# Two graph convolutions and a layer norm: the last chunk's second branch summed by column halves in two banks

### What does this kernel compute?

```python
def _cxin_conv(x, a, eps, W, b):
    ax = a @ x
    h = ax + (1.0 + eps[0]) * ax
    for i in range(3):
        h = relu(h @ W[i].T + b[i])
    return h

out1 = _cxin_conv(x, adj, eps1, W1, b1)      # branch 1
out2 = _cxin_conv(x2, adj, eps2, W2, b2)     # branch 2
y = x + concatenate((out1, out2), axis=1) @ Wm.T + bm
out = (y - mean(y)) / sqrt(var(y) + 1e-5)    # over the 128 features
```

### Which lines change?

In the last chunk branch 2 is summed in two banks (`sum_half`), columns 0 to 255 in one and 256 to 511 in the other, all 16 groups as matmuls of 256 columns. The six groups that are left behind branch 1's sum are first all added to half 0; those of half 1 follow, with branch 1's layers and two layers of half 0 among them. Each half has its own semaphores. The bias matmuls stand directly ahead of the layer that they belong to. x is added into the rows' banks by two matmuls of an identity with x's high and low parts, so the last chunk has no addition on VectorE, and statistics and normalising read PSUM. Half 0 is normalised by ScalarE, half 1 by VectorE. The norm of the chunk before the last stands ahead of branch 1's first split.

```diff
+        sum_half = [spare, acc[1]]
+        mlp2_half = [[mlp[1], spare], [turned, acc[0]], [spare2, mlp[1]]]
...
+            def accumulate_half(half, g):
+                if g == 0 and half == 1:
+                    pe.wait_ge(h_ready[1], (LAST - 1) * STAGES + 1)
+                s = g % RING
+                cols = columns(half)
+                bank = sum_half[half]
+                for u in range(GSLOTS):
+                    t = g * GSLOTS + u
+                    xh = x_hi[:, 1, t * D:(t + 1) * D]
+                    xl = x_lo[:, 1, t * D:(t + 1) * D]
+                    at = slice(u * COLS + cols.start, u * COLS + cols.stop)
+                    nc.tensor.matmul(bank[:, cols], xh, a_hi[:, s, at], start=(t == 0), stop=False)
+                    nc.tensor.matmul(bank[:, cols], xl, a_hi[:, s, at], start=False, stop=False)
+                    last = nc.tensor.matmul(bank[:, cols], xh, a_lo[:, s, at], start=False, stop=(t == T - 1))
+                return last
...
+            def half_layer(l, half):
+                cols = columns(half)
+                o = mlp2_half[l][half][:, cols]
+                k = LAYERS + l
+                pe.wait_ge(half_hi_ready[half], l + 1)
+                nc.tensor.matmul(o, w_hi[:, k, :], h_hi[:, 1, cols], start=False, stop=False)
+                nc.tensor.matmul(o, w_lo[:, k, :], h_hi[:, 1, cols], start=False, stop=False)
+                pe.wait_ge(half_lo_ready[half], l + 1)
+                nc.tensor.matmul(o, w_hi[:, k, :], h_lo[:, 1, cols], start=False,
+                                 stop=True).then_inc(half_layer_done[half], 1)
...
-            def rows_bias(half):
+            def rows_open(half):
+                cols = columns(half)
+                o = rows_half[half][:, cols]
                 for n, row in enumerate((row_hi, row_lo)):
-                    nc.tensor.matmul(rows_half[half][:, columns(half)], ones[:, 0:P], row[:, LAYERS * D:],
-                                     start=(n == 0), stop=False)
+                    nc.tensor.matmul(o, ones[:, 0:P], row[:, LAYERS * D:], start=(n == 0), stop=False)
+                x = slice(LAST * COLS + cols.start, LAST * COLS + cols.stop)
+                for part in (x_hi, x_lo):
+                    nc.tensor.matmul(o, ident_r[:, :], part[:, 0, x], start=False, stop=False)
...
                     while behind <= s - lags[s]:
-                        accumulate(1, c, behind).then_inc(group_used, 1)
+                        if c is LAST:
+                            accumulate_half(0, behind)
+                            accumulate_half(1, behind).then_inc(group_used, 1)
+                        else:
+                            accumulate(1, c, behind).then_inc(group_used, 1)
...
-            chunk(LAST, LAST - 1, LAST_LAGS, early_layers)
-            for l in range(2):
-                for half in range(2):
-                    bias_first(l, half)
-            for half in range(2):
-                layer(1, LAST, 0, half)
-            for half in range(2):
-                bias_first(2, half)
-            rows_bias(0)
-            pe.wait_ge(h_ready[0], count(LAST, STAGES, LAYERS, None))
-            rows_bias(1)
-            for half in range(2):
-                layer(1, LAST, 1, half)
-            rows_branch1(0, 0)
-            for half in range(2):
-                layer(1, LAST, 2, half)
-            rows_branch1(0, 1)
-            rows_branch2_high(0)
-            rows_branch2_low(0)
-            rows_branch1(1, 2)
-            rows_branch2_high(1)
-            rows_branch1(1, 3)
-            rows_branch2_low(1)
+            chunk(LAST, LAST - 1, LAST_LAGS)
+
+            accumulate_half(0, SPLIT)
+            accumulate_half(0, SPLIT + 1)
+            layer(0, LAST, 0)
+            for g in range(SPLIT + 2, GROUPS - 1):
+                accumulate_half(0, g)
+            accumulate_half(0, GROUPS - 1).then_inc(half_done[0], 1)
+            layer(0, LAST, 1)
+            accumulate_half(1, SPLIT)
+            accumulate_half(1, SPLIT + 1)
+            bias_first(0, 0)
+            half_layer(0, 0)
+            accumulate_half(1, SPLIT + 2)
+            layer(0, LAST, 2)
+            accumulate_half(1, SPLIT + 3)
+            bias_first(1, 0)
+            half_layer(1, 0)
+            accumulate_half(1, SPLIT + 4)
+            accumulate_half(1, SPLIT + 5).then_inc(half_done[1], 1)
+
+            bias_first(2, 0)
+            half_layer(2, 0)
+            bias_first(0, 1)
+            half_layer(0, 1)
+            bias_first(1, 1)
+            rows_open(0)
+            rows_branch1(0)
+            half_layer(1, 1)
+            rows_branch2(0)
+            bias_first(2, 1)
+            half_layer(2, 1)
+            rows_open(1)
+            rows_branch1(1)
+            rows_branch2(1)
...
+            def half_high(n, half):
+                cols = columns(half)
+                dst = h_hi[:, 1, cols]
+                if n == 0:
+                    act.wait_ge(half_done[half], 1)
+                    last = nc.scalar.activation(dst, sum_half[half][:, cols], ACT.Copy, scale=gain[:, 1:2])
                 else:
-                    cols = columns(half)
-                    nc.scalar.activation(h_hi[:, b, cols], mlp2_half[l][half][:, cols],
-                                         ACT.Relu).then_inc(half_hi_ready, 1)
+                    act.wait_ge(half_layer_done[half], n)
+                    last = nc.scalar.activation(dst, mlp2_half[n - 1][half][:, cols], ACT.Relu)
+                last.then_inc(half_hi_ready[half], 1)
+
+            def first_norm():
+                act.wait_ge(shift_ready, 1)
+                act.wait_ge(normed_free, LAST + 1)
+                for j in range(TILES)[tiles_of(0)]:
+                    cols = slice(j * D, (j + 1) * D)
+                    nc.scalar.activation(normed[:, cols], rows_half[0][:, cols], ACT.Identity, bias=shift[:, j:j + 1],
+                                         scale=scale[:, j:j + 1]).then_inc(first_norm_ready, 1)
...
+            for step in range(3):
+                norm_step(LAST - 1, step)
+            split_h(0, LAST, 0)
+            split_h(0, LAST, 1)
+            half_low(0, 0)
+            split_h(0, LAST, 2)
+            half_low(1, 0)
+            split_h(0, LAST, 3)
+            half_low(2, 0)
+            half_low(0, 1)
+            half_low(3, 0)
+            half_low(1, 1)
+            half_low(2, 1)
...
+            look(0)
+            half_low(3, 1)
+            invert(LAST, 0)
+            for k in range(3):
+                refine(LAST, k, 0)
+            dve.wait_ge(refined[2], LAST + 1)
+            first = tiles_of(0)
+            nc.vector.scalar_tensor_tensor(out=shift[:, first], in0=mv[:, first, 0], scalar=-1.0, in1=scale[:, first],
+                                           op0=ALU.mult, op1=ALU.mult).then_inc(shift_ready, 1)
+            look(1)
+            invert(LAST, 1)
+            for k in range(3):
                 refine(LAST, k, 1)
-                normalise(LAST, j, 0)
-            refine(LAST, 2, 1)
-            for j in second:
+            for j in range(TILES)[tiles_of(1)]:
                 normalise(LAST, j, 1)
```

More of the change, by code:

```diff
@@ L42 @@
 NORM_STEP = 13
-EARLY = (4, 2, 0)
+SPLIT = GROUPS - LAST_LAGS[-1]
 WARM = 8
-TAIL = ([(0, 0, None), (0, 1, None), (0, 2, None), (1, 0, None), (0, 3, None)]
-        + [(1, n, half) for n in range(1, STAGES) for half in range(2)])
 def columns(half):
@@ L63, in count @@
     return m * per_chunk + (n + 1 if half is None else 2 * n + half + 1)
-def half_hi_count(n, half):
-    return 1 if n == 0 else 2 * n + half
 def build(nc, x1, x2, adj, wts, bias_row, out):
@@ L97, in build @@
         ident = sb("ident", [P, P])
+        ident_r = sb("ident_r", [P, P], F32R)
         ln_eps = sb("ln_eps", [P, 1])
@@ L111, in build @@
         scale = sb("scale", [P, TILES])
+        shift = sb("shift", [P, TILES])
         normed = sb("normed", [P, COLS])
@@ L124, in build @@
         spare2 = pb("spare2")
-        mlp2_half = [[mlp[1], spare], [turned, acc[0]], [acc[1], spare2]]
+        sum_half = [spare, acc[1]]
+        mlp2_half = [[mlp[1], spare], [turned, acc[0]], [spare2, mlp[1]]]
         rows_half = [merged, mlp[0]]
@@ L152, in build @@
         ident_ready = sem("ident_ready")
+        ident_r_ready = sem("ident_r_ready")
         acc1_done = sem("acc1_done")
@@ L159, in build @@
         h_lo_ready = [sem(f"h_lo_ready{b}") for b in range(2)]
-        half_hi_ready = sem("half_hi_ready")
+        half_done = [sem(f"half{i}_done") for i in range(2)]
+        half_hi_ready = [sem(f"half{i}_hi_ready") for i in range(2)]
+        half_lo_ready = [sem(f"half{i}_lo_ready") for i in range(2)]
+        half_layer_done = [sem(f"half{i}_layer_done") for i in range(2)]
         merge_done = sem("merge_done")
@@ L170, in build @@
         refined = [sem(f"refined{k}") for k in range(3)]
+        shift_ready = sem("shift_ready")
         norm_ready = sem("norm_ready")
```

(184 more changed lines are left out.)

### Where does the old version spend its time?

One profiled execution on the slowest core, in us unless ns is written; L12 is line 12 of the kernel. 1 busy time (PEld: TensorE's weight loads), 2 busy tenths in 40 slices (PEclk: granted clock), 3 DMA queues, 4 the chain that ended last, 5 costly groups with the idle time before them and its releaser, 6 DMA issues.

```text
span 416.2 us, 5221 instructions
## 1 busy us (share of the span) xinstructions
PE 407.4 (98%) x1807; PEld 335.0 (80%) x1807; DVE 263.1 (63%) x419; ACT 203.0 (49%) x244; POOL 12.6 (3%) x19
## 2 busy tenths in 40 slices
PE   6999999999999999999999999999999999999994
PEld 4888888888888888888888888888888888888884
DVE  4899676368562866629664476636866377663265
ACT  5766654455444444445543565435634445443131
POOL 0070000000000000000000000000000000000000
PEclk9999999999999999999999999999999999999996
DMA  7998774248542484426744186433854249540000
GB/s 250 405 402 310 232 265 158 102 134 296 176 161 100 162 264 169 151 101 190 288 152 151 50 284 217 157 123 107 292 181 151 101 165 291 175 151 0 2 26 25
DMA packets 22315, 74.06 MB, mean 178 GB/s; under 512 B 2529, under 2 KB 2785, under 8 KB 22306
## 3 DMA queue, kind: packets, MB, share of 16 engines
q1 hardware_dynamic: 21746, 72.11, 49.7%
q0 software_dynamic: 560, 1.84, 1.3%
HBM read 71.83 MB, written 2.10 MB: 178 GB/s over the span
## 4 chain that ended last, share of the span: by engine, by line
PE 97%; DMA 1%; DVE 1%; SPq 0%; ACT 0%; issue 0%; DVEq 0%
PE acc L278 28%; PE acc L279 28%; PE acc L282 28%; PE mlp L298 3%; PE mlp L294 3%; PE mlp L295 3%; DMA x_in<-x 1%; PE merged L298 1%; PE merged L295 1%; PE merged L294 1%; PE turned L321 1%; DVE normed L612 0%; SPq L206 0%; DVE x_lo L529 0%; PE acc L310 0%; ACT x_hi L434 0%
## 5 line engine op out<-in xcount | busy, mean ns | idle before, releaser
L278 PE MATMUL acc<-a_hi,x_hi 128*128 128x512 f32 x512 | 200.6, 392 | 1.7 <-DVE x_lo L529 1.3
L279 PE MATMUL acc<-a_hi,x_lo 128*128 128x512 f32 x512 | 199.9, 390 | 0.0
L282 PE MATMUL acc<-a_lo,x_hi 128*128 128x512 f32 x512 | 199.4, 389 | 0.0
L543 DVE TENSOR_TENSOR a_lo<-a_in,a_hi 128x1024 fp32r<-128x1024 f32 x124 | 152.7, 1244 | 56.6 <-ACT a_hi L447 55.3
L447 ACT CAST a_hi<-a_in 128x1024 fp32r<-128x1024 f32 x124 | 127.8, 1047 | 32.9 <-DMA a_in<-adj_t 31.5
L278 PEld LDWEIGHTS acc<-a_hi,x_hi 128*128 128x128 f32 x512 | 96.1, 188 | 23.4 <-DVE x_lo L529 2.8
L282 PEld LDWEIGHTS acc<-a_lo,x_hi 128*128 128x128 f32 x512 | 96.1, 188 | 20.9 <-DVE a_lo L539 0.4
L279 PEld LDWEIGHTS acc<-a_hi,x_lo 128*128 128x128 f32 x512 | 96.1, 188 | 20.3
L463 ACT ACTIVATE h<-mlp,consts 128x512 f32<-128x512 f32 x45 | 30.9, 687 | 89.5 <-PE mlp L298 89.5
L548 DVE CAST h_hi<-h 128x512 fp32r<-128x512 f32 x60 | 25.6, 426 | 61.2 <-ACT h L463 54.2
L552 DVE TENSOR_TENSOR h_lo<-h,h_hi 128x512 fp32r<-128x512 f32 x60 | 41.5, 692 | 2.0
(11 more groups left out here) (106 smaller groups left out, 159.4 us busy)
## 6 DMA issues: line engine op xcount, KB each, us to landing
a_in<-adj_t SPq DMA_DIRECT2D x124, 512.0 KB, 4.0
x_sb<-x SPq DMA_DIRECT2D x8, 256.0 KB, 6.3
a_in<-adj_t SPq DMA_DIRECT2D x8, 256.0 KB, 5.7
x_in<-x SPq DMA_DIRECT2D x8, 256.0 KB, 6.2
out<-normed POOLq DMA_DIRECT2D x7, 256.0 KB, 5.0
consts<-wts SPq DMA_DIRECT2D x1, 516.5 KB, 6.5
out<-normed SPq DMA_DIRECT2D x2, 128.0 KB, 1.8
row_in<-bias_row SPq DMA_DIRECT2D x1, 2.5 KB
```

Of the source, the lines that this page charges most:

```text
L278: nc.tensor.matmul(acc[b][:, :], xh, ah, start=(t == 0), stop=False)
L279: nc.tensor.matmul(acc[b][:, :], xl, ah, start=False, stop=False)
L282: last = nc.tensor.matmul(acc[b][:, :], xh, al, start=False, stop=(t == T - 1))
L543: nc.vector.tensor_tensor(a_lo[:, s, :], a_in[:, g % LOADS, :], a_hi[:, s, :].bitcast(F32), ALU.subtract).then_inc(a_lo_ready, 1)
```

### How long did it take before?

| | |
|---|---|
| time, median of 3 runs | 416.38 us (416.38 to 416.83) |
| the profiled execution, its own time | 417.86 us |
| the profiled execution, its span | 416.2 us |
| mean granted clock of TensorE in the span | 0.991 |
| busy: TensorE | 407.4 us (98%) |
| busy: TensorE weight load | 335.0 us (80%) |
| busy: VectorE | 263.1 us (63%) |
| busy: ScalarE | 203.0 us (49%) |
| chain of waits that ended last | TensorE 97%, DMA 1%, VectorE 1% |

### Did it help?

New time over old: 1.0089, so slower.

The changed kernel takes 420.9 us as the median of four runs (419.09 to 422.98) against 416.5 us (416.38 to 416.83): the ratio on record, which is not the quotient of the medians, is 1.0089, interval 1.0053 to 1.0125. It is slower by about 1%, clear of the noise, and outside the range of 415.1 to 417.6 us. Both kernels' times differ from execution to execution, and the longer ones go with a lower mean granted clock. The changed kernel took 419.09 and 419.27 us with a mean granted clock of 0.998, and 422.98 and 422.54 us with 0.983 and 0.985.

The account below looks back on a forecast made before the run. TensorE was taken to bound the end of the last chunk, its matmuls almost without a gap. Added terms of +2.0 us and savings of -2.35 us gave a net -0.3 us: 416.1 us, range 415.1 to 417.6 us.

Parts of the forecast that it names:

- The steps: One-row bias matmuls stand in seven stretches instead of two, fourteen steps instead of four: 10 x 0.09 = 0.9 us more.
- The gain from the clock: Behind the one-row matmuls the clock fell to 0.74 and 0.50; with dense work it was to hold: -1.5 us.
- The strongest way to the slower side: Scattered one-row and 128-column matmuls let the clock fall to 0.50 before the last row products: 417.5 us; slower, chance 0.24.
- The pace of the narrow matmuls: Branch 2's 96 matmuls of 512 columns become 192 of 256, each pair 0.006 us dearer: 0.6 us more.
- The identity matmuls: Adding x by identity matmuls brings four more narrow matmuls to TensorE's stream: 0.5 us more.
- the end: Last residual add of 0.44 us falls away; half 1's refinements no longer alternate with half 0's normalising, about -0.2 us.
- shorter waits: Waits of half 1 on layer products were to give some -0.2 us.
- The faster way: Narrow matmuls keep the wide ones' pace per column and the steps hide: near 415.2 us; faster, chance 0.3.

### Why was the prediction wrong?

The main cause: the change scatters the sixteen one-row bias matmuls over seven stretches of the tail, and each step between one-row and 128-row matmuls holds TensorE up. With nothing altered but these matmuls having 128 rows (zeros below the bias), the changed kernel took 416.89 us where it took 422.53 us unaltered on the same chip, and TensorE's stream behind branch 1's sum was 19.53 us long instead of 21.89, at a granted clock of 1.00 in both. With the sixteen matmuls left at one row but gathered in two stretches, the stream was 20.34 us long and the kernel took 417.78 us. Where the clock held, the change cost 2.4 us (419.02 against 416.61 us), of which these steps are 1.6. The rest is the clock, which fell in two of the four timed runs and so lifts their median to 420.9 us. By times and mean clocks it held in ten of ten executions with 128 rows and fell in seven of thirteen of the unaltered kernel; in the one of these that was traced the fall cost 4 us more.

Point by point:

- **The steps were foreseen, at about half their price.** The prediction took 0.09 us for each of ten added steps, 0.9 us. It counted the late start of the first matmul of the new kind. The trace of before already had a second late start: behind the first one-row matmul of a stretch, at 403.66 us, the next starts 0.22 us later and not 0.1175. Fourteen steps cost 2.4 us in the changed kernel, four cost about 0.8 us in the kernel before (416.61 us at the upper clocks, 415.82 with 128 rows), so the ten added ones cost about 1.6 us; taking ten away by gathering saved 1.55 us of TensorE's stream. This is a mis-sized term. The second late start in the trace of before (start us, duration us, instruction):

```profile
403.88 0.28 PE L310 MATMUL acc<-ones,row_lo 1*128 1x256 f32 x1
```

- **The gain from the clock was the step that failed.** The prediction took 1.5 us off, since the trace of before had a clock of 0.74 and 0.50 for two microseconds each, and expected the clock to hold in a denser tail. Two things were wrong. The trace was of an execution of 417.86 us in which the clock fell, but the 1.5 us were taken off a time of 416.38 us, at which executions had kept it: those of before between 416.03 and 416.79 us have a mean clock of 0.995 to 0.998. There was nothing to gain against that time. And the tail is not denser: in the changed kernel TensorE starts 14 or 15 matmuls in two microseconds where 18 and 20 start with 128-row biases. In the traced execution in which the clock fell, it did so at about 407.8 us (estimated from the 0.95 of the window from 406 to 408 us), 2.8 us after the end of branch 2's sum, and stayed at half until TensorE was done. The seven executions with low clocks took 422.53 to 423.45 us, against 418.52 to 420.01 of the six others. Even these six lie above the range: without the 1.5 us the prediction's own sum is 417.5 us, and the mis-sized terms, 0.7 us for the steps and 0.5 for the narrow matmuls, make up most of the rest.
- **The strongest way to the slower side was named rightly and priced too low.** The prediction had the fall give back 1.5 us, 417.5 us in all, and gave the slower side a chance of 0.24. In the changed kernel the traced fall takes 4.0 us (25.88 us from branch 1's sum to the last matmul, against 21.89), as nearly the whole of the tail behind it runs at half.
- **The pace of the narrow matmuls was also mis-sized.** The prediction reckoned 0.006 us for each pair of 256-column matmuls in place of one of 512, from four narrow starts. Over 99 of them it is 0.0094 us, 0.9 us for all 96, and the wide matmuls among them start 0.2311 us apart instead of 0.2292, another 0.2 us: 1.1 us where 0.6 had been put down. No run of its own takes this part alone; it is read from the traces, in which the stretch up to branch 1's sum is 40.22 us in both kernels with wide matmuls and 40.80 to 40.91 us in the four traces with narrow ones.
- **The identity matmuls and the end were about right.** Without the add, and with the two halves' refinements apart, the way from the last matmul to the end of the span is 4.90 us instead of 5.52, 0.62 less; 0.64 had been expected. The four identity matmuls are four starts at the narrow pace, 0.5 us, as expected; no run takes them alone. Nor does one take the 0.2 us that shorter waits were to save.
- **The faster way was summed wrongly.** Narrow matmuls at the wide pace and steps that hide take 0.6 and 0.9 us off the forecast, so that it would be 414.5 us and not 415.2; the outcome was on the other side, and this changed nothing.

The sum at the upper clock, from these: 1.1 + 0.5 + 1.6 - 0.6 = 2.6 us. Measured: six executions of the changed kernel have a median of 419.02 us, ten of before 416.61, a difference of 2.4 us; the 0.2 us between them stay open. And without any one-row matmuls in either, the changed kernel took 416.89 us and the one before 415.82: what is left of the change is a loss of 1.1 us, which is about the narrow and the identity matmuls (1.6 us) less the shorter end (0.6 us). Summing by halves hid half 0's layers under half 1's sum, but TensorE had almost no gap there to fill: with 128-row biases and the clock at 1.00 it starts 18 and 19 matmuls in the two windows from 404 to 408 us in the kernel before, and 18 and 20 in the changed one. No gain from the hiding shows.

The Trainium skill's page "TensorE: Matmul & The Clock Gate", in the section "The mechanism", lists that a weight load overlaps matmuls in flight only when it goes to another row group of the array, while the paragraph above that list also lets a load into the background weight buffer be pulled ahead. The list alone does not fit this trace: between matmuls of all 128 rows the load starts 0.12 us ahead of its matmul, while the one before still runs, and it loses this lead where the number of rows changes. On this the measurement decides; which buffer a load went to is not shown by any run here.

The Trainium skill's page "TensorE: Matmul & The Clock Gate" says in "What's actually happening" that the clock's default is the lower one and that activity releases it. The traces agree in so far as the clock is 0.50 from 412 to 414 us in the changed kernel with 128-row biases, whose last matmul ended at 410.11. In the tail with its steps it fell to 0.50 although TensorE is recorded as busy for 2.00 of 2.00 us. Why one execution of a program falls and the next does not is not shown by any run here. With 128-row biases neither kernel fell ahead of its end in twenty executions, by their times and mean clocks, so the one-row matmuls have to do with it; which part of them lowers the clock is not settled. The gathered version kept all sixteen and shows no such fall in ten executions, which speaks for the steps; but the kernel before gathers them too, in two stretches of eight with layers between, and fell in twenty of thirty.

### What carries over to other kernels?

Count the changes of kind in TensorE's stream, not only its matmuls: here a bias row of one partition between 128-row matmuls cost two late starts on the way in and two on the way out, about 0.4 us for the pair, and the same bias with its other 127 rows zeroed kept the starts 0.12 us apart. In the kernel before, that edit alone gave 415.82 us, where it took 416.61 at the upper clocks and 417.94 over all its executions. Where a program runs on the edge of a clock drop, compare its profile's own time and mean clock with the timed runs before a gain is taken off a time that may not contain the loss. Splitting a sum to hide what follows gained nothing here, where the engine had almost no gaps: look for them in the timeline first.

### What did the runs show of the hardware?

- A step between one-row and 128-row matmuls makes two starts late, 0.21 and 0.22 us instead of 0.12; the trace shows the weight load of the first matmul of the new kind starting with that matmul and no longer ahead of it. At the lower clock the starts at the steps are 0.34 to 0.39 us apart instead of 0.22.
- One-row matmuls among themselves keep the pace, 0.12 us at 256 columns.
- Matmuls of 256 columns cost about 4% more per column than those of 512: a pair takes 0.0094 us more than the 0.2292 of a wide one.
- Two traced executions of one and the same program took 419.09 and 423.45 us; in the longer one the granted clock was 0.50 for TensorE's last 9 us.
